# Reordered ends of the local-attention pipeline, split turning of probabilities, and row normalising moved to ScalarE in a four-stage transformer kernel

**Profiler page.** One profiled execution on the slowest core, in us unless ns is written; L12 is line 12 of the kernel. 1 busy time (PEld: TensorE's weight loads), 2 busy tenths in 40 slices (PEclk: granted clock), 3 DMA queues, 4 the chain that ended last, 5 costly groups with the idle time before them and its releaser, 6 DMA issues.

```text
span 2427.6 us, 60848 instructions
## 1 busy us (share of the span) xinstructions
PE 2350.2 (97%) x25488; PEld 1423.9 (59%) x25488; DVE 1884.5 (78%) x3376; ACT 1487.6 (61%) x2142; POOL 1195.7 (49%) x932
## 2 busy tenths in 40 slices
PE   7998999999999999999999999988899999999998
PEld 6785666666666666666666666645555555455443
DVE  6889899999999999999999989957866766445222
ACT  3344666666666666666666666643476777566443
POOL 2336777777777777777777777721211111101000
PEclk9999999999999999999999999988999999999999
DMA  3000000000000000000000100002010100120110
GB/s 127 9 8 6 2 2 28 10 8 7 28 11 8 7 28 11 13 2 28 11 13 3 35 2 11 2 4 87 10 41 6 41 33 15 55 85 30 36 43 22
DMA packets 36183, 56.29 MB, mean 23 GB/s; under 512 B 6397, under 2 KB 20869, under 8 KB 35657
## 3 DMA queue, kind: packets, MB, share of 16 engines
q1 hardware_dynamic: 35912, 52.40, 6.8%
HBM read 51.19 MB, written 1.19 MB: 22 GB/s over the span
## 4 chain that ended last, share of the span: by engine, by line
PE 72%; DVE 19%; ACT 4%; issue 3%; POOL 1%; DVEq 0%; POOLq 0%; ACTq 0%
PE w L1607 9%; PE w L1597 9%; PE w L676 6%; PE w L657 6%; PE w L667 5%; DVE turned L1147 4%; PE w L427 4%; PE py L697 4%; PE w L721 3%; PE w L750 3%; DVE norm L1154 2%; PE w L731 2%; PE pt L780 2%; PE py L784 2%; PE w L1690 2%
## 5 line engine op out<-in xcount | busy, mean ns | idle before, releaser
L438 ACT ACTIVATE prob<-logit 128x512 f32<-128x512 f32 x224 | 137.7, 631 | 285.2 <-DVE logit L446 285.2
L1597 PE MATMUL w<-qT,m_fc 128*128 128x512 f32 x544 | 267.6, 604 | 0.4 <-ACT turned L1856 0.4
L1332 POOL TENSOR_TENSOR straight_odd<-straight_odd,turned 128x1024 f32<-128x1024 f32 x96 | 226.7, 2371 | 65.5 <-DVE turned L1147 65.5
L468 POOL TENSOR_TENSOR prob<-prob,rden 128x1024 f32<-128x1024 f32 x112 | 213.8, 1909 | 90.2 <-DVE rden L457 90.2
L1147 DVE TENSOR_TENSOR turned<-w,rot 128x512 f32<-128x512 f32 x384 | 245.5, 681 | 0.0
L1332 POOL TENSOR_TENSOR straight<-straight,turned 128x1024 f32<-128x1024 f32 x96 | 226.7, 2372 | 36.1 <-DVE turned L1147 36.1
L1326 POOL TENSOR_TENSOR straight_odd<-straight_odd,rnorms 128x1024 f32<-128x1024 f32 x96 | 180.7, 1903 | 118.2 <-DVE rnorms L1168 118.2
L1154 DVE TENSOR_REDUCE norm<-sq 128x16 f32<-128x1024 f32 x192 | 224.2, 1209 | 0.0
L487 POOL TENSOR_TENSOR fresh_roots<-fresh_means,eps 128x1 f32<-128x1 f32 x64 | 12.3, 192 | 393.0 <-DVE fresh_means L475 393.0
L1326 POOL TENSOR_TENSOR straight<-straight,rnorms 128x1024 f32<-128x1024 f32 x96 | 180.7, 1903 | 43.0 <-DVE rnorms L1168 43.0
L676 PE MATMUL w<-b_wqkv,m_proj 128*128 128x512 f32 x384 | 190.4, 618 | 2.1 <-DVE logit L446 2.1
(11 more groups left out here) (285 smaller groups left out, 5332.6 us busy)
## 6 DMA issues: line engine op xcount, KB each, us to landing
b_wqkv<-gates SPq DMA_DIRECT2D x64, 256.0 KB, 3.7
b_wqkv<-in_b_wqkv SPq DMA_DIRECT2D x18, 512.0 KB, 3.6
ctxT<-in_ctxT SPq DMA_DIRECT2D x64, 64.0 KB, 1.8
b_wo<-in_b_wo SPq DMA_DIRECT2D x6, 512.0 KB, 3.7
m_fc<-in_m_fc SPq DMA_DIRECT2D x1, 2304.0 KB, 8.8
m_proj<-in_m_proj SPq DMA_DIRECT2D x1, 2304.0 KB, 12.8
m_fc<-in_m_fc SPq DMA_DIRECT2D x8, 256.0 KB, 3.8
m_proj<-in_m_proj SPq DMA_DIRECT2D x8, 256.0 KB, 3.7
```

Of the source, the lines that this page charges most:

```text
L468: pool.tensor_tensor(flat, flat, k.rden[:, s, :, None].broadcast_to([P, HEADS, SEQ]), ALU.mult).then_inc(k.prob_ready, 1)
L1332: pool.tensor_tensor(k.straights[s][:, i, :, :], k.straights[s][:, i, :, :], k.turned[:, i, :, :], ALU.add).then_inc(added, 1)
L1597: pe.matmul(claim(("hidden", J, c)), k.m_fc[:, x, c * P:(c + 1) * P], k.m_xT[:, q, :], start=True, stop=True).then_inc(k.ring_full, 1)
```

**Starting point.**

- median of 3 runs: 2427.15 us (2426.22 to 2431.37)
- profiled execution: 2429.43 us, span 2427.6 us
- busy, TensorE: 2350.2 us, 97%
- busy, VectorE: 1884.5 us, 78%
- busy, ScalarE: 1487.6 us, 61%
- busy, GpSimd: 1195.7 us, 49%
- chain that ended last: PE 72%, DVE 19%, ACT 4%, issue 3%, POOL 1%

**Task.**

```python
x = x + _L0_xattn_ref(_layernorm(x), ...)   # cross attention, 16 heads of 64, mask
x = x + _L0_ffn_ref(_layernorm(x), ...)     # six layers of local attention and gated feed-forward
x = x + _L1_xattn_ref(_layernorm(x), ...)   # small cross attention, 16 heads of 8
x = x + _L1_ffn_ref(_layernorm(x), ...)     # fp8 linear layer
x = x + _L2_xattn_ref(_layernorm(x), ...)   # small cross attention
x = x + _L2_ffn_ref(_layernorm(x), ...)     # 8 experts and a shared one, top 2
x = x + _L3_xattn_ref(_layernorm(x), ...)   # small cross attention
x = x + _L3_ffn_ref(_layernorm(x), ...)     # 8 experts, top 2

# one layer of _L0_ffn_ref
x = attn_layer(shift_tokens(x), ...) + x    # qkv, l2norm, rotary, window of 32, Wo
x = ffn_layer(shift_tokens(x), ...) + x     # layernorm, (a * gelu(gate)) @ W2
```

**Patch.**

- Start: the increments that give 71 semaphores their first values are issued half by TensorE and half by ScalarE; before, those two had a quarter each and GpSimd had half, behind the constants. TensorE does eight products on the identity, which nobody reads, before its first transpose. The second tile's x is turned and copied before the first tile's keys, and in one step the turning of probabilities stands behind the next tile's scores.
- End of the local layers: the last probabilities are turned and attended earlier, the last hidden chunks, output products, unshifts and back-transposes move to other places of slots 0 to 3, and the third back-transpose uses bank w0.
- Slots 0 to 15: the row product stands between the two halves of the turned probabilities; `occupy` is called once for each slot.
- y is written by ScalarE (x times root, plus minus mean times root), in the slot after, from two more small GpSimd operations for each tile; VectorE no longer writes it there.

```diff
@@ -73,2 +73,3 @@
         k.fresh.roots = sb("fresh_roots", [P, 2, 1])
+        k.fresh.below = sb("fresh_below", [P, 2, 1])
         k.normed = sb("normed", [P, 2, P])
@@ -255,2 +256,4 @@
         k.fresh.normed = sem("fresh_normed", PHANTOM)
+        k.fresh.scaled = sem("fresh_scaled")
+        k.fresh.lowered = sem("fresh_lowered")
 
@@ -369,3 +372,3 @@
         def _(pe):
-            for s, first in primed[0::4]:
+            for s, first in primed[0::2]:
                 pe.sem_inc(s, first)
@@ -375,3 +378,3 @@
         def _(act):
-            for s, first in primed[1::4]:
+            for s, first in primed[1::2]:
                 act.sem_inc(s, first)
@@ -385,3 +388,3 @@
         def _(pool):
-            gpsimd_program(nc, pool, k, primed[2::4] + primed[3::4])
+            gpsimd_program(nc, pool, k)
 
@@ -554,3 +557,3 @@
 
-    w = k.w0 if q == QUADS - 1 else k.w1
+    w = (k.w1, k.w1, k.w0, k.w0)[q]
     return w[:, 0:256], w[:, 512:768]
@@ -804,3 +807,5 @@
             pe.wait_ge(k.shifted, FIRST + STEPS)
-        elif q < QUADS - 1:
+        elif q == 2:
+            pe.wait_ge(k.z_fed, ALL_QUADS)
+        else:
             pe.wait_ge(k.back_added, q)
@@ -855,28 +860,31 @@
         quad_turn(LAST - 1)
-        turn_out(0)
-        end_hidden(LAST - 1, 0)
         turn_probs(STEPS - 1, False)
-        end_hidden(LAST - 1, 1)
+        end_hidden(LAST - 1, 0)
         pe.wait_ge(k.pT_ready, FIRST + STEPS)
         attend_tensor(pe, k, (STEPS - 1) % 2, k.w2).then_inc(k.o_psum, 1)
-        turn_out(1)
-        end_hidden(LAST - 1, 2)
+        turn_out(0)
+        end_hidden(LAST - 1, 1)
         rows(STEPS // 2 - 1, STEPS + 2)
         rows_end(STEPS // 2 - 1)
-        end_output(LAST - 1)
+        end_hidden(LAST - 1, 2)
         end_in()
 
-    def in_slot(u):
+    def in_slot(u, place):
 
-        if u == 0:
-            turn_out(2)
+        if (u, place) == (0, "end"):
+            end_output(LAST - 1)
+            turn_out(1)
+        if (u, place) == (1, "scores"):
             end_turn()
-        if u == 1:
+        if (u, place) == (1, "end"):
             for c in range(3):
                 end_hidden(LAST, c)
-        if u == 2:
             end_output(LAST)
-        if u == 3:
+        if (u, place) == (2, "end"):
+            turn_out(2)
+        if (u, place) == (3, "end"):
             turn_out(3)
 
+    for i in range(8):
+        pe.matmul(k.w2[:, 0:P], k.ident[:, :], k.ident[:, :], start=True, stop=True)
     turn_x(-TILES)
@@ -903,2 +911,4 @@
             values(g - 1)
+        if g == -TILES:
+            turn_x(g + 1)
         if is_cross(g):
@@ -911,3 +921,3 @@
             rows(p, g)
-        if is_cross(g + 1) and g >= -TILES:
+        if is_cross(g + 1) and g > -TILES:
             turn_x(g + 1)
@@ -921,3 +931,3 @@
             hidden(hid, 1, g)
-        if before2:
+        if before2 and g != 2 - TILES:
             turn_probs(g - 2, before)
@@ -931,2 +941,4 @@
             cross_scores(g - 1)
+        if g == 2 - TILES:
+            turn_probs(g - 2, before)
         if hid is not None:
@@ -997,6 +1009,6 @@
         unshift(0)
-        gelu(LAST - 1, 0)
         turned_probs(g)
-        gelu(LAST - 1, 1)
+        gelu(LAST - 1, 0)
         outputs(g)
+        gelu(LAST - 1, 1)
         unshift(1)
@@ -1004,10 +1016,10 @@
 
-    def in_slot(u, work):
+    def in_slot(u, place):
 
-        if u == 0 and not work:
-            unshift(2)
-        if u == 0 and work:
+        if (u, place) == (0, "front"):
             quad_normalise(LAST)
+        if (u, place) == (1, "turned x"):
             affine(LAST)
-        if u == 1 and work:
+            unshift(2)
+        if (u, place) == (1, "front"):
             for c in range(3):
@@ -1015,3 +1027,3 @@
             act.preload_act_table_set("natural_log_exp_and_others")
-        if u == 3 and not work:
+        if (u, place) == (2, "front"):
             unshift(3)
@@ -1046,2 +1058,4 @@
             act.copy(k.v2[:, 1 - s, :, :], k.w2[:, :]).then_inc(k.v_ready, 1)
+        if g == -TILES:
+            turned_x(g + 1)
         if is_cross(g):
@@ -1049,3 +1063,3 @@
             act.copy(k.kT[:, s, :, :], k.w1[:, :]).then_inc(k.kT_ready, 1)
-        if is_cross(g + 1):
+        if is_cross(g + 1) and g > -TILES:
             turned_x(g + 1)
@@ -1225,5 +1239,7 @@
         fed(LAST - 2, k.py)
+        gate(LAST - 1, 0)
         add_back(0)
         first_stats(0)
-        gate(LAST - 1, 0)
+        dve.wait_ge(k.o_psum, FIRST + STEPS)
+        dve.memset(k.end.hid[64:P, 2, :], 1.0)
         first_normalise()
@@ -1231,6 +1247,2 @@
         gate(LAST - 1, 1)
-        dve.wait_ge(k.o_psum, FIRST + STEPS)
-        dve.memset(k.end.hid[64:P, 2, :], 1.0)
-        add_back(1)
-        gate(LAST - 1, 2)
         dve.wait_ge(k.row_psum, p + 1)
@@ -1238,3 +1250,3 @@
         quad_stats(LAST)
-        fed(LAST - 1, k.end.lines)
+        gate(LAST - 1, 2)
 
@@ -1243,3 +1255,4 @@
         if u == 0:
-            add_back(2)
+            fed(LAST - 1, k.end.lines)
+            add_back(1)
         if u == 1:
@@ -1247,4 +1260,5 @@
                 gate(LAST, c)
-        if u == 2:
             fed(LAST, k.end.lines)
+        if u == 2:
+            add_back(2)
         if u == 3:
@@ -1685,3 +1699,3 @@
         else:
-            pe.wait_ge(k.back_added, QUADS - 1)
+            pe.wait_ge(k.back_added, 2)
         for b in range(2):
@@ -1731,9 +1745,12 @@
 
-    def turn_probs(W):
+    def turn_pairs(W, pairs):
         w = logits_bank(k, W)
         pe.wait_ge(d.exp, PHANTOM + W + 1)
-        for h in range(PAIRS):
+        for h in pairs:
             mm = pe.transpose(w[:, h * P:(h + 1) * P],
                               k.prob[:, W % 2, 2 * h:2 * h + 2, :].rearrange("p a m -> p (a m)"), k.ident[:, :])
-        mm.then_inc(d.pT_psum, 1)
+        return mm
+
+    def turn_probs(W):
+        turn_pairs(W, range(PAIRS)).then_inc(d.pT_psum, 1)
 
@@ -1751,2 +1768,3 @@
             scores(before[2])
+        layers_in_slot(u, "scores")
         if work:
@@ -1760,6 +1778,5 @@
             turn_quantised(PRODUCT_AT[u])
-        layers_in_slot(u)
+        layers_in_slot(u, "end")
         if u > END_SLOTS:
             occupy()
-            occupy()
         if before2:
@@ -1767,5 +1784,7 @@
         if before:
-            turn_probs(before[2])
+            turn_pairs(before[2], range(PAIRS // 2))
         if before2:
             rows(before2[0], before2[2], u)
+        if before:
+            turn_pairs(before[2], range(PAIRS // 2, PAIRS)).then_inc(d.pT_psum, 1)
 
@@ -1889,2 +1908,8 @@
 
+    def fresh_normalise(t, W):
+        n, s = k.fresh, W % 2
+        act.wait_ge(n.lowered, W + 1)
+        act.activation(k.y[:, t, :], k.x[:, t, :], ACT.Identity, bias=n.below[:, s, :],
+                       scale=n.roots[:, s, :]).then_inc(n.normed, 1)
+
     def turned_quantised(q):
@@ -1910,2 +1935,4 @@
             turned_x(work[2])
+        if work_at(u - 3):
+            fresh_normalise(*work_at(u - 3)[1:])
         if job:
@@ -1920,6 +1947,6 @@
             gelu(job, 3)
-        layers_in_slot(u, False)
+        layers_in_slot(u, "turned x")
         if work:
             front(work[0], work[2])
-        layers_in_slot(u, True)
+        layers_in_slot(u, "front")
         if u < LEAD:
@@ -1999,7 +2026,6 @@
         dve.wait_ge(d.updated, PHANTOM + W + 1)
+        if W > 1:
+            dve.wait_ge(k.fresh.lowered, W - 1)
         stats_vector(dve, k, k.fresh, PHANTOM + W + TILES, W % 2, k.x[:, t, :])
 
-    def fresh_normalise(t, W):
-        normalise_vector(dve, k, k.fresh, PHANTOM + W + TILES, W % 2, k.x[:, t, :], k.y[:, t, :]).then_inc(k.fresh.normed, 1)
-
     def stats(n, t, W):
@@ -2132,5 +2158,2 @@
             normalise(after[1], after[2])
-        before3 = work_at(u - 3)
-        if before3 and u <= LEAD:
-            fresh_normalise(before3[1], before3[2])
         if before2 and u < LEAD:
@@ -2148,4 +2171,2 @@
             gates(*GATES_AT[u])
-        if before2 and u >= LEAD:
-            fresh_normalise(before2[1], before2[2])
         layers_in_slot(u)
@@ -2172,2 +2193,11 @@
 
+    def fresh_gpsimd(W):
+        n, s = k.fresh, W % 2
+        pool.wait_ge(n.normed, PHANTOM + W + TILES - 1)
+        rstd_gpsimd(pool, k, n, PHANTOM + W + TILES, s)
+        pool.wait_ge(n.rstd, PHANTOM + W + TILES + 1)
+        pool.tensor_tensor(n.below[:, s, :], n.means[:, s, 0:1], n.roots[:, s, :], ALU.mult).then_inc(n.scaled, 1)
+        pool.wait_ge(n.scaled, W + 1)
+        pool.tensor_tensor(n.below[:, s, :], k.zero4[:, 0:1], n.below[:, s, :], ALU.subtract).then_inc(n.lowered, 1)
+
     def biased(n, t, W):
@@ -2186,3 +2216,3 @@
         if before2:
-            rstd_gpsimd(pool, k, k.fresh, PHANTOM + before2[2] + TILES, before2[2] % 2)
+            fresh_gpsimd(before2[2])
         if u == SIM_AT - 1:
@@ -2345,3 +2375,3 @@
 
-def gpsimd_program(nc, pool, k, primed):
+def gpsimd_program(nc, pool, k):
     pool.memset(k.ident[:, :], 0.0).then_inc(k.powers, 1)
```

(45 more changed lines are left out.)

**Estimate beforehand.** Hand-offs between engines, not TensorE's work, were taken to set the time where the change acts. Gains 3.5 + 5 + 2.7 + 1.3 = 12.5 us, less 3 us, left about 9.5 us: 2417.5 us, range 2409 to 2427.

**After the run.** The kernel needs nearly the same time, 0.4% less.

| kernel | median, us | range, us | ratio to the kernel before, 95% interval |
|---|---|---|---|
| before | 2428.11 | 2426.22 to 2431.37 | |
| changed | 2417.13 | 2414.58 to 2425.08 | 0.996 [0.9946, 0.9973] |
| changed, measured again beside other runs of before | 2418.19 | 2416.17 to 2420.83 | 0.9961 [0.9949, 0.9974] |

The change takes about 10 to 11 us off, 0.4%. The profiled execution of the first measurement took 2425.08 us, the slowest of its set, and that of the second 2416.17 us; both traces are used, and the difference between them is part of the story. One execution of the changed kernel was disturbed (6010.87 us): the range leaves it out, and without it the median is 2417.07 us.

What follows compares the result with a forecast made beforehand.

Steps and rivals of the forecast that it cites:

- VectorE's normalise: Slots 4 to 15: 0.26 us on the chain leaves five slots, 1.3 us saved.
- The reordered end of the local layers: Output products of 2.58 and 4.50 us moved into idle time: perhaps 5 us with the earlier attend, net of returning waits.
- The start: First queries, the second tile's key copy and a turn of probabilities wait less; 3.5 us taken off.
- One idle product less: Slots: saves about 1.7 us in a slow slot and about 1 us in the slot before, 2.7 us together.
- the reserve of 3 us for such falls: 3 us set against the gains for slots where the granted clock falls, and for ScalarE's extra operation among the expert slots.
- The row product between the halves: Slots: 0.22 us on the chain only changes places in most slots; no term in the sum.
- The small help forecast for the slots that quantise: The row product's earlier end helps the two quantising slots a little; no size given.
- ScalarE's added operation among the expert slots: Its cost among the expert slots shares the 3 us set against the gains.
- The other outcome: Clock drops for most of slots 4 to 15, each costing about 3 us, ending near 2434 us; slower by over 0.2%: 0.07.

**Why the prediction was right in its sum and wrong in its parts.**

The main cause of the gain is that ScalarE, not VectorE, writes the normalised rows y. Alone, on the kernel before, it took the time from 2428.8 to 2420.4 us (ratio 0.9963 [0.9949, 0.9978]). With everything else of the change but without it, the kernel took 2426.3 us (ratio 0.9995 [0.9986, 1.0005]); the whole change took 2418.2 beside the same runs of the kernel before. So the part is worth 8.4 us alone and 8.1 us on top of the rest. The time came out at 2417.1 us where 2417.5 had been forecast, but the forecast had the largest gain in the wrong place, and that the number fits so well is luck: the errors of its terms cancel.

- **VectorE's normalise was priced at 1.3 us, five slots of 0.26 us; the part was worth 8.4 us.** This is the term that was mis-sized most. The 1.3 us are there: in two traces with and without this part that stand within 0.2 us of each other at 1686 us, five tile-to-tile times (from one tile's score maximum to the next tile's) ahead of the experts are 0.26 us shorter each. Two things were missed. First, TensorE's clock in the slots ahead of the experts. In these two traces TensorE idles 1.42 us (with) and 1.86 us (without) from 1688 to 1692 us while it waits for VectorE, and from 1692 to 1696 us the clock is 1.00 and 0.51. Three tile-to-tile times take 6.63, 6.66 and 6.63 us with this part and 7.79, 9.38 and 8.44 without, 5.7 us together; by the last of these slots the two are 6.9 us apart, 6.7 of it grown behind 1686 us. That the shorter idle time is what keeps the clock up is the reading of this one pair; no run varied the idle time alone. The Trainium skill, TensorE: Matmul & The Clock Gate, Part 1, says that the gate follows how busy the array has been recently and knows only half and full rate; the traces agree, with 0.50 and 1.00 wherever a window lies in one state, and the same eight score passes at 1.98 and 1.09 us. Second, the operation had a wait in front. In two quantising slots among the experts that wait was on the chain, 0.76 us of GpSimd operations, then the normalise of 0.53 us and the hand-offs; without the part they take 14.69 and 21.56 us, with it 13.81 and 20.42, 2.0 us less.

- **The reordered end of the local layers was priced at 5 us; alone it gave 2.3.** At tile 2 it is 5.3 us ahead, as forecast. Both output products stay on the chain; the one at half clock only moved to where it takes 2.85 us instead of 4.50. But a stretch of half clock follows from 1644 to 1656 us, and scores, attend and two idle products (3.71 us) of slot 3 now lie in it: 13.36 us from one tile to the next instead of 8.48. What comes back as other waits was set too small. That trace is of a slow execution, 2429.4 us; three of the ten took 2419.5 to 2423.4, so how much comes back differs from one execution to the next.

- **The start was priced at 3.5 us and gave 2.5, by another way.** Warm-up products and new order together moved the first four tiles by about 1 us at most, to either side: the products began at 6.28 us, behind the semaphore increments that TensorE had been given (the chain has 4.31 us of issue there), and held up a tile ready at 4.9 us. What was won, 3.8 us at the fifth tile, of which about 2.7 is left when the local layers begin, is a clock fall near 62 us (0.70) that no longer comes. Six traces with the new order have the fifth maximum at 68.9 to 69.7 us and three without it at 73.4 to 74.2; which piece of the new order does it was not isolated.

- **One idle product less was priced at 2.7 us, 1.7 in a slow slot and 1 in the slot before; at most 1.3 us are seen, in the slow slot alone.** With the second put back the kernel took 2419.7 us against 2417.1 and 2418.2, but its ratio to the runs of the kernel before beside it, 0.9961, is the changed kernel's own, so in the time the price is not resolved. In the traces two idle products take 3.47 us where one takes 2.07, in a stretch of low clock, and that tile-to-tile time is 11.72 us instead of 10.42 (11.26 in the kernel with one idle product and the row product behind the pairs); no slot behind it is longer. The changed kernel's executions spread more, 2414.6 to 2425.1 against 2417.6 to 2420.6, and in the slowest of them the clock was 0.50 from 1732 to 1740 us; the reserve of 3 us for such falls was of the right kind. The same page of the Trainium skill says that the start of the full clock can differ between executions of one kernel; the two traces of the changed kernel agree with that, as the eight warm-up products, which begin at 6.28 us in both, take 3.76 and 3.45 us and the first queries 2.23 and 2.02.

- **The row product between the halves was said only to change places; it costs about 3 us.** With the row product behind all eight pairs the kernel took 2414.2 us, against 2417.1 and 2418.2, and its trace is 3.2 us shorter from tile 6 to 16. The small help forecast for the slots that quantise is there, 11.61 instead of 11.84 us, and is lost in the slot behind, 9.62 instead of 8.80. The step that failed looked at the row product's own 0.22 us and not at what it waits for: VectorE's key operation of 1.29 us. Before, a late row product delayed only itself; between the halves, it delays the probabilities, their copy and the next scores.

- **For ScalarE's added operation among the expert slots a share of a 3 us reserve was set aside; it costs next to nothing.** Most of those slots keep their length, 11.49 us from tile to tile, to 0.01 us; two are longer, by 0.36 and 0.43 us, and one is 0.74 us shorter.

- **The other outcome was priced below its own terms.** If the clock fell in most of the twelve slots 4 to 15, at 3 us each, the time was to end near 2434 us; that is 16.5 us above the forecast, five or six such slots and not most of twelve. In the traced execution of 2425.1 us three tile-to-tile times with a clock fall are longer than in the other trace, by 0.9 to 2.7 us.

The errors cancel: about 7 us too little for the normalise, and a reserve of 3 us for clock falls that these measured parts already contain, against 2.7 us too much for the end, 1 for the start, 1.4 or more for the idle product, and 3 for the row product that was counted as nothing. The kernel before also came out 1 us slower than the figure that the forecast started from (2428.1 against 2427.15), so 11.0 us were won where about 9.5 were forecast. The parts measured alone, 8.4, 2.3 and 2.5 us, with 3 lost to the split, give 10.2, and 11.5 with 1.3 for the idle product, close to the 10 to 11 measured; that sum is a check, not proof that they add. They do not add slot by slot: at tile 7 the three parts alone are 2.5, 0.2 and 4.0 us ahead, 6.7 together, the two traces of the changed kernel 7.9 and 12.1, and the kernel without ScalarE's part 11.9. From tile 7 to 16 the changed kernel is then 7.4 and 2.7 us slower than the kernel before, and without ScalarE's part 9.4.

**What to carry to other kernels.**

Price an operation by its own time and by the wait in front of it, where that wait is on the chain: an operation priced at 0.26 us in five slots was worth another 1 us in each of two slots in which the next engine's result had to come first. (Most of its 27 us of waiting lay where nothing depended on it, and was worth nothing.) Moving it to an engine that was idle there was worth more than all the reordering. Before a piece of work is slipped between two halves of another, look at what it waits for, because the second half will wait too. And in a stretch where TensorE's clock falls now and then, a lead won upstream is no gain until it has passed the next slots: read the same milestone of each tile in both traces, not the length of the stage that was changed.

**What the runs showed that was not expected.**

- A small difference in waiting went with a large one in time: behind 1.86 us of TensorE's idle time the clock fell to 0.51 and the next two tile-to-tile times were 7.79 and 9.38 us, behind 1.42 us it stayed at 1.00 and they were 6.63 and 6.66.
- The same program differs from execution to execution by 10 us (2414.6 to 2425.1), while the kernel before stays within 5.2 us. Two traces of it, 8.9 us apart, differ in where the clock falls lie: 3 us by the first tile of the small attentions and another 4.6 between tiles 7 and 16. One trace of such a kernel is a poor measure of it.
- A leading part can lose all that it won within one slot: 5.3 us ahead at one tile, 0.4 us at the next.
